# Six banks for ACT and POOL, four for VectorE, in a ring of five PSUM places with fixed owners

### Which function is being tuned?

```python
x = x0 = e                                   # (1024, 40, 16)
for k in (k0, k1, k2):                       # (128, H, 40), H = 40, 128, 128
    x = jnp.einsum('bhd,bmd,ohm->bod', x, x0, k)
    outputs.append(jnp.sum(x, axis=-1))
h = jnp.concatenate([z, dense_ctx], axis=1)  # z: the three outputs, (1024, 384)
h = jnp.maximum(h @ W_top1 + b_top1, 0.0)
h = jnp.maximum(h @ W_top2 + b_top2, 0.0)
y = h @ W_top3
```

### What does the change do?

Six of the ten banks of a chunk (24 of 40 m) go to ACT and POOL, four (16 of 40) to VectorE, in the order A D A A D A D A A D. Since the pattern has the length of the ring, places 0, 2 and 3 always serve ACT, 1 and 4 always VectorE. TensorE's wait before it writes a place is then always for the engine of that same kind. The buffer `scaled` has a sixth part, POOL makes five adds for a chunk where it made four, and its gathers are spread over 20 adds of a group where they were spread over 16.

```diff
-ABANKS = DBANKS = STEPS // 2
+PATTERN = "ADAAD"
+ORDER = PATTERN * (STEPS // RING)
+A_RING, D_RING = PATTERN.count("A"), PATTERN.count("D")
+ABANKS, DBANKS = ORDER.count("A"), ORDER.count("D")
+D_AT = [i for i in range(STEPS) if ORDER[i] == "D"]
 ADDS = ABANKS - 1
 STTS = DBANKS * BANK_M
...
-                    if i % 2 and due(K + 1):
-                        fold(K, t % TILE_CHUNKS, i // 2, s)
+                    if ORDER[i] == "D" and due(K + 1):
+                        fold(K, t % TILE_CHUNKS, ORDER[:i].count("D"), s)
...
-                    if i % 2:
+                    if ORDER[i] != "A":
                         return
                     K = T * TILE_CHUNKS + g * CHUNKS + c
-                    a = i // 2
+                    a = ORDER[:i].count("A")
...
-            def wait_act_bank(K, a):
-                if due(ABANKS * K + a + 1):
-                    pe.wait_ge(act_done, ABANKS * K + a + 1)
-
-            def wait_dve_bank(K, d):
-                if due(STTS * K + BANK_M * (d + 1)):
-                    pe.wait_ge(stt_done, STTS * K + BANK_M * (d + 1))
+            def wait_act_banks(n):
+                if due(n):
+                    pe.wait_ge(act_done, n)
+
+            def wait_dve_banks(n):
+                if due(n):
+                    pe.wait_ge(stt_done, BANK_M * n)
...
-                    start = zero and g == 0
-                    if i % 2 == 0:
+                    n = ORDER[:i].count(ORDER[i])
+                    if ORDER[i] == "A":
                         if s == 0:
                             pe.wait_ge(xL_ready, S + 1)
-                        if start and c == 0:
-                            pass
-                        elif start and c == 1 and i < RING:
-                            wait_act_bank(K - 1, i // 2)
-                        elif i < RING:
-                            wait_dve_bank(K - 2, (i + RING) // 2)
-                        else:
-                            wait_dve_bank(K - 1, (i - RING) // 2)
-                        bank(s, g % 2, c, i // 2).then_inc(y_act, 1)
-                    elif not (start and c == 0):
-                        if i < RING:
-                            wait_act_bank(K - 1, (i + RING) // 2)
-                        else:
-                            wait_act_bank(K, (i - RING) // 2)
+                        wait_act_banks(ABANKS * K + n + 1 - A_RING)
+                        bank(s, g % 2, c, n).then_inc(y_act, 1)
+                    elif not (zero and g == 0 and c == 0):
+                        wait_dve_banks(DBANKS * (K - 1) + n + 1 - D_RING)
                         half, prior = (g % 2, c - 1) if c else ((g + 1) % 2, CHUNKS - 1)
-                        bank(s, half, prior, ABANKS + i // 2).then_inc(y_dve, 1)
+                        bank(s, half, prior, ABANKS + n).then_inc(y_dve, 1)
...
-            for d in range(DBANKS):
-                i = 2 * d + 1
-                if i == MAKE_G:
+            for d, i in enumerate(D_AT):
+                if d == DBANKS // 2:
                     make_G(K - 1, TILES - 1, TILE_CHUNKS - 2)
-                if i < RING:
-                    wait_act_bank(K, (i + RING) // 2)
-                else:
-                    wait_dve_bank(K - 1, d)
+                wait_dve_banks(DBANKS * K + d + 1 - D_RING)
                 bank(i, (GROUPS - 1) % 2, CHUNKS - 1, ABANKS + d).then_inc(y_dve, 1)
```

More of the change, by code:

```diff
@@ L456, in _ @@
             for d in range(DBANKS):
-                fold(ALL_CHUNKS - 1, TILE_CHUNKS - 1, d, 2 * d + 1)
+                fold(ALL_CHUNKS - 1, TILE_CHUNKS - 1, d, D_AT[d])
             sum_x2(ALL_CHUNKS - 1, TILE_CHUNKS - 1)
```

### What does the profiler show before the change?

One profiled execution on the slowest core, in us unless ns is written; L12 is line 12 of the kernel. 1 busy time (PEld: TensorE's weight loads), 2 busy tenths in 40 slices (PEclk: granted clock), 3 DMA queues, 4 the chain that ended last, 5 costly groups with the idle time before them and its releaser, 6 DMA issues.

```text
span 1415.4 us, 26075 instructions
## 1 busy us (share of the span) xinstructions
PE 1330.7 (94%) x5628; PEld 986.0 (70%) x5628; DVE 1120.5 (79%) x2978; ACT 806.7 (57%) x2805; POOL 1005.0 (71%) x870
## 2 busy tenths in 40 slices
PE   1779999999999999999999999999999999999997
PEld 1456676777677776777677776777767777777776
DVE  3378898888888888888888888888888887766562
ACT  1356665566666655666565566665565655545461
POOL 7587877777777777777777778777777776643340
PEclk9999999999999999999999999999999999999999
DMA  5532222222212221222222222212222222120000
GB/s 171 180 73 66 63 66 67 52 59 61 59 45 61 66 66 47 64 59 53 51 63 66 58 53 66 59 44 57 65 67 54 56 64 54 40 64 2 3 2 1
DMA packets 132158, 83.72 MB, mean 59 GB/s; under 512 B 93871, under 2 KB 99247, under 8 KB 131776
## 3 DMA queue, kind: packets, MB, share of 16 engines
q1 hardware_dynamic: 121792, 79.89, 20.4%
q0 software_dynamic: 10240, 2.64, 2.3%
HBM read 75.91 MB, written 3.94 MB: 56 GB/s over the span
## 4 chain that ended last, share of the span: by engine, by line
PE 73%; POOL 8%; DVE 7%; issue 6%; ACT 3%; DMA 1%; SPq 1%; DVEq 1%; ACTq 0%; POOLq 0%
PE Y L689 16%; PE Y L690 16%; PE Y L691 16%; PE pX L598 13%; POOL acc L338 4%; DVE prod L384 4%; PE pG L610 3%; POOL rows L305 3%; PE pP L622 3%; DVE acc L420 3%; ACT scaled L532 3%; PE pP L667 1%; PE pG L622 1%; PE pG L586 1%; PE pP L662 1%
## 5 line engine op out<-in xcount | busy, mean ns | idle before, releaser
L532 ACT ACTIVATE scaled<-Y,eT 128x128 f32<-128x128 f32 x2560 | 729.4, 370 | 544.9 <-PE Y L691 528.8
L420 DVE SCALAR_TENSOR_TENSOR acc<-Y,eT,acc 128x128 f32<-128x128 f32 x2560 | 713.7, 342 | 214.3 <-PE Y L691 172.5
L689 PE MATMUL Y<-k1H,xH 128*128 128x512 f32 x1280 | 645.2, 504 | 4.2 <-DVE acc L420 2.7
L338 POOL TENSOR_TENSOR acc<-acc,scaled 128x512 f32<-128x512 f32 x384 | 506.6, 1319 | 156.8 <-ACT scaled L532 149.1
L691 PE MATMUL Y<-k1H,xL 128*128 128x512 f32 x1280 | 506.1, 395 | 0.0
L690 PE MATMUL Y<-k1L,xH 128*128 128x512 f32 x1280 | 506.1, 395 | 0.0
L305 POOL DMA_INDIRECT rows<-in_table,idx x300 | 298.1, 994 | 50.1 <-issue 23.6
L689 PEld LDWEIGHTS Y<-k1H,xH 128*128 128x128 f32 x1280 | 241.8, 189 | 101.7 <-DVE acc L420 31.6
L690 PEld LDWEIGHTS Y<-k1L,xH 128*128 128x128 f32 x1280 | 243.1, 190 | 92.5 <-issue 50.0
L334 POOL TENSOR_TENSOR acc<-scaled 128x512 f32<-128x512 f32 x128 | 165.8, 1295 | 163.3 <-ACT scaled L532 162.8
L691 PEld LDWEIGHTS Y<-k1H,xL 128*128 128x128 f32 x1280 | 240.7, 188 | 57.1
(11 more groups left out here) (56 smaller groups left out, 295.9 us busy)
## 6 DMA issues: line engine op xcount, KB each, us to landing
prod<-e SPq DMA_DIRECT2D x224, 240.0 KB
eRep<-e SPq DMA_DIRECT2D x32, 240.0 KB
rows<-in_table,idx POOLq DMA_INDIRECT x300
eBlk<-eT SPq DMA_DIRECT2D x256, 10.0 KB
e<-rows SPq DMA_DIRECT2D x192, 20.0 KB
G<-in_k SPq DMA_DIRECT2D x1, 2560.0 KB, 11.2
mixed<-e SPq DMA_DIRECT2D x32, 80.0 KB
k<-in_k SPq DMA_DIRECT2D x1, 2560.0 KB
```

Source lines behind the costliest of these rows:

```text
L338: pool.tensor_tensor(total, total, scaled[:, i, :], ALU.add).then_inc(add_done, 1)
L420: dve.scalar_tensor_tensor(total, Y[s % RING][:, q * H:(q + 1) * H], eT[:, g % 2, c, m:m + 1], total, ALU.mult, ALU.add).then_inc(stt_done, 1)
L532: o = act.activation(scaled[:, a, q * H:(q + 1) * H], Y[s % RING][:, q * H:(q + 1) * H], ACT.Copy, scale=eT[:, g % 2, c, m:m + 1])
L689: pe.matmul(y_, xH[:, half, x], k1H[:, w], start=True, stop=False)
```

### How fast was the old version?

| | us |
|---|---|
| time, median of 3 executions | 1427.83 |
| the profiled execution's own time | 1417.3 |
| its span | 1415.4 |
| TensorE matmuls busy | 1330.7 (94%) |
| VectorE busy | 1120.5 (79%) |
| POOL busy | 1005.0 (71%) |
| ACT busy | 806.7 (57%) |
| TensorE busy in the first 60 us | 22.27 |
| TensorE busy from 1240 to 1370 us | 130.00 |

### What happened to the run time?

The edit cost 5.1% of the run time.

The changed kernel takes 1498.41 us (median, 1493.65 to 1500.61) against 1427.13 us before in the same session: a ratio of 1.051, 95% interval 1.0487 to 1.0532. One of the four executions of the kernel before took 2687.81 us, and the ratio leaves it out; the other three took 1423.69 to 1427.83 us. The profiled execution has a span of 1491.8 us against 1415.4 (the profiled execution of the kernel before, 1417.3 us, was faster than the others). The kernel before had medians between 1421.74 and 1427.13 us in three sessions, so a difference between times of two sessions is uncertain by some 5 us; the ratios are each taken within one session.

The account below looks back on a forecast made before the run. TensorE was taken as the bound before and after. Half of the 37.1 us wait before pX, about 18 us, would go from 1427.8 us, plus under 1 us in the last chunk's tail: 1410 us, range 1388 to 1438.

Parts of the forecast that it names:

- TensorE is the bound: Mid-kernel stretch of 168 us: TensorE busy 163.04 us, its idle time nearly all before pX matmuls awaiting VectorE's product, 37.1 us.
- The loads: Over 128 chunks: VectorE's folds lose 143 us, ACT's scalings gain 146 us, POOL's adds gain 169 us.
- All stay below TensorE's 163 of 168 us: Mid-kernel stretch: POOL about 151 us, VectorE 126, ACT 120, all under TensorE; half the pX wait, about 18 us, goes.
- POOL's last add ends about 1.2 us later: End of each chunk: two of POOL's banks back to back delay its last add about 1.2 us, and the next fold.
- Products lengthen beside a busier POOL: VectorE's products: contention with POOL's adds, taken from a step of 0.68 to 1.77 us, would cover more of the time.
- The strongest way to the other side: Each chunk's first fold: POOL delays it, TensorE's ring stops 0.3 us a chunk more, about 1466 us; slower by over 2%: 0.12.

### Why was the prediction wrong?

The main cause of the outcome: the change gives POOL a fifth add of 1.31 us in each chunk and puts ACT's last two banks side by side. POOL's sum for a chunk then ends later, the first fold of VectorE waits for it, the first product of a group stands behind that fold in VectorE's order, and TensorE's next pX matmul (the first layer for the next group) stands behind the product. The median stop there grew from 0.88 to 1.93 us, and the clock fell behind many of these stops. With VectorE's products moved one step ahead, and nothing else touched, the changed kernel fell from 1498.4 to 1425.3 us; with POOL's last add left out (and its gathers spread over 16 adds again) it fell to 1411.1 us, below the kernel before (1421.7 us).

Step by step, what was predicted and what came:

- *TensorE is the bound, with idle time mainly before pX, which waits for a product of VectorE.* Right: of 76.4 us of longer span, 42.4 are TensorE's idle time, and its wait before pX rose from 37.1 to 77.9 us. One reading in it was off: the 37.1 us are of the whole span, while in the 672 us from 400 us on TensorE was idle for 19.5 us, of which some 14 were before pX and 5 before the matmuls of G. By that rate, an estimate, some 25 us of the wait lay in the 1,200 us in which all engines work in step, and the rest near the start.
- *The loads: VectorE 143 us less, ACT 146 us and POOL 169 us more.* Near: the folds fell by 138 us and ACT's scalings rose by 132 us, and POOL's busy time rose by 184 us. Since the longer span changes shares, only these totals can be compared.
- *All stay below TensorE's 163 of 168 us, so TensorE remains the bound, and half of the wait before pX (18 us) goes because VectorE has less to do.* This step failed. It compared mean loads, and took the wait before pX for a sign that VectorE was overloaded. In the kernel before, the first fold of a group started 1.73 us after its bank was complete (the median over the sixth to the 28th of 32 groups, and one group read in the timeline), just after POOL's last add had ended: the product was late because of POOL, with VectorE idle for 0.97 us of it in front of the fold. Work taken from VectorE's folds could not help there, and did not: its idle time before the folds rose from 214.3 to 423.5 us, and the wait before pX, forecast to lose 18 us, grew by 40.8 us. The row of that fold does not show it, since it names a matmul of TensorE as the releaser.
- *POOL's last add ends about 1.2 us later.* Right in size: in the groups read in the timeline the fold starts 2.80 us after its bank in place of 1.73, so 1.07 us more. Wrong in what it was set against: I took VectorE's spare time as room for it. But this fold stands right in front of a product that TensorE takes four steps on, and there was no room left; 0.88 us of the 1.07 came out as a longer stop (1.93 against 1.05 us).
- *Products lengthen beside a busier POOL.* That they are longer beside POOL's adds is so: in the kernel before, the 75 products with no add beside them took 0.68 us, the 99 with over 0.6 us of an add beside them 1.62 us. But they did not get longer by the change: 1134 ns against 1148 ns. With an added operation on POOL in the kernel before they took 1550 ns.
- *The strongest way to the other side: POOL holds back the first fold of each chunk, TensorE's ring stops for 0.3 us a chunk more, 1466 us.* Its first half came true, with a chance of 0.12 that was far too small. Its second half did not: TensorE hardly waited for a place of the ring (3.8 us, 4.2 before), but stopped about 1 us longer before pX once in each group of four chunks. That the idle time came out near (38 us foretold, 42.4 measured) is in part luck. What was not in it is the clock: it fell to half its rate 17 times, for 3.41 us each, at the stops before pX, and TensorE's busy time rose by 34.0 us for the same matmuls.

Two costs can be told apart by the runs. Where products stand behind the fold, the end of POOL's sum costs: the ratio to the kernel before fell from 1.051 to 1.017 with the middle one of POOL's five adds left out (1446.9 us), and to 0.992 with the last one left out instead (1411.1 us). With the products one step earlier, ahead of it, POOL's rate is left: 1425.3 us with five adds, with POOL busy 157.29 of 168 us, and 1390.7 us with four. The Trainium skill, "GPSIMD Engine Reference", section 3.1 "Elementwise — side-by-side cycle accounting", puts POOL's two-input add at about 2.6 cycles an element; at the page's 1.2 GHz that is 1.11 us for 512 elements, an estimate without the dispatch. The trace has 1.31 us for one add, so each bank moved from VectorE, where it took 1.12 us straight from PSUM, costs 1.14 us on ACT and 1.31 us on POOL.

What stays open: what decides whether the clock falls at a stop, about 7 us by which the changed kernel with earlier products and four adds lies above the kernel before with earlier products (1383.3 us), and whether another order of six and four, with ACT's last bank earlier, keeps the change from costing anything, which was not tried.

### What carries over to other kernels?

Before taking load from the engine that a wait names, follow the wait one step further: an instruction in an in-order queue is late either because the queue is full or because the one ahead of it waits for a third engine, and only in the first case does less work help. The idle time of that engine tells which. When an in-order engine serves two chains, put the item that the bottleneck needs soonest ahead of the one that may have to wait; here that one number was worth 2.8% in the kernel before and brought the changed kernel back to the time of the kernel before (ratio 1.0016). It did not make the change free: with the number in both, the change still costs 42 us. And set the end of a chain of additions against the step at which its result is used, not its sum against the period.

### What did the hardware show that was not expected?

- Stops of TensorE of 1.88 us and more came with 3.41 us at half the clock in some cases and not in others: 17 times in the changed kernel, while eleven stops of 1.78 to 2.76 us there, and one of 3.57 us in the kernel before, passed at full clock. A stop of TensorE could thus cost more than its own length: 42.4 us more idle time came with 34.0 us of slower matmuls.
- POOL was full at 94% busy, 157.29 of 168 us: its rows show about 0.1 us between any two operations.
- One more add on POOL in each chunk, with buffers of its own, raised the mean product of VectorE from 1148 to 1550 ns, with single ones of up to 4457 ns (2190 ns before).
